# A graph network's top-p attention: the spread of the logits from key sums, a bounded count, search points by ScalarE and VectorE, logits of step 0 at other places

**Profiler page.** How to read it: one execution, slowest core, us unless ns; L and a number is a source line. 1 busy time by engine, 2 the same in 40 slices (tenths; PEclk the granted TensorE clock), 3 DMA queues, 4 the chain that set the end, 5 groups by cost and what they waited for, 6 DMA issues and landing times.

```text
span 3218.9 us, 40854 instructions
## 1 busy us (share of the span) xinstructions
PE 2982.8 (93%) x12036; PEld 2080.2 (65%) x12036; DVE 2580.1 (80%) x7750; ACT 2382.0 (74%) x2920; POOL 1338.4 (42%) x2143
## 2 busy tenths in 40 slices
PE   5799954999999999889999999999999999999997
PEld 3688843887788877654446666666666666666665
DVE  3577788777777777635629999999999999999995
ACT  4777743777777777738548888888888888888881
POOL 0676671777667766403521222322322322323223
PEclk8999987999999999999999999999999999999999
DMA  4221110121211121020011111111111111111110
GB/s 148 78 70 62 60 39 28 57 63 58 63 60 57 58 65 57 14 73 18 24 54 48 57 52 57 57 50 57 57 50 58 53 52 60 50 57 56 50 56 27
DMA packets 126024, 177.81 MB, mean 55 GB/s; under 512 B 13232, under 2 KB 60144, under 8 KB 125680
## 3 DMA queue, kind: packets, MB, share of 16 engines
q1 hardware_dynamic: 124896, 173.98, 17.2%
q10 hardware_dynamic: 784, 0.23, 0.0%
HBM read 157.38 MB, written 16.78 MB: 54 GB/s over the span
## 4 chain that ended last, share of the span: by engine, by line
DVE 42%; ACT 18%; issue 17%; PE 14%; POOL 7%; DMA 0%; DVEq 0%; ACTq 0%; POOLq 0%; SPq 0%
ACT dump L648 10%; DVE scratch L1223 6%; DVE scratch L1183 5%; DVE shared L1188 4%; DVE scratch L1142 4%; PE acc L843 4%; POOL minus L436 4%; ACT probs L625 4%; DVE probs L1025 3%; PE sx L820 3%; PE sx L894 2%; PE acc L894 2%; DVE shared L1197 2%; DVE shared L1195 2%; ACT xt L670 1%
## 5 line engine op out<-in xcount | busy, mean ns | idle before, releaser
L648 ACT ACTIVATE dump<-probs,minus 128x4096 int8<-128x4096 f32 x320 | 1184.7, 3702 | 201.7 <-POOL minus L436 201.2
L843 PE MATMUL acc<-nodes,xt 128*128 128x256 f32 x4096 | 986.7, 383 | 71.5 <-ACT xt L670 67.3
L843 PEld LDWEIGHTS acc<-nodes,xt 128*128 128x128 f32 x4096 | 770.0, 191 | 299.1 <-ACT xt L670 104.3
L820 PE MATMUL sx<-big,adj_ring 128*128 128x512 f32 x2048 | 917.5, 594 | 9.4 <-DVE parts L1044 8.2
L820 PEld LDWEIGHTS sx<-big,adj_ring 128*128 128x128 f32 x2048 | 372.0, 190 | 401.3 <-issue 387.1
L670 ACT ACTIVATE xt<-tr 128x512 f32<-128x512 f32 x512 | 297.7, 591 | 358.9 <-PE tr L832 334.8
L820 PE MATMUL sx<-nodes,adj_ring 128*128 128x257 f32 x2048 | 486.6, 383 | 16.9 <-DMA adj_ring<-adj_t_dram 16.3
L820 PEld LDWEIGHTS sx<-nodes,adj_ring 128*128 128x128 f32 x2048 | 374.5, 191 | 67.8 <-DMA adj_ring<-adj_t_dram 15.2
L832 PE MATMUL tr<-ident,probs 128*128 128x128 f32 x2048 | 308.8, 274 | 79.1 <-DVE small L1334 79.0
L414 POOL TENSOR_TENSOR parts<-adj_ring 128x256 f32<-128x256 f32 x256 | 310.6, 1213 | 167.3 <-DVE probs L1000 76.7
L1025 DVE TENSOR_SCALAR_CACHE_REDUCE probs<-logits 128x1024 f32<-128x1024 f32 x256 | 305.1, 1221 | 56.9 <-PE logits L807 55.1
(11 more groups left out here) (284 smaller groups left out, 3746.4 us busy)
## 6 DMA issues: line engine op xcount, KB each, us to landing
adj_ring<-adj_t_dram SPq DMA_DIRECT2D x512, 256.0 KB, 2.7
q_dram<-probs SPq DMA_DIRECT2D x32, 256.0 KB, 2.5
q_tile<-q_dram SPq DMA_DIRECT2D x64, 128.0 KB, 2.7
nodes<-x_in_dram SPq DMA_DIRECT2D x4, 1024.0 KB, 10.6
base_dram<-parts SPq DMA_DIRECT2D x32, 128.0 KB, 1.7
parts<-base_dram SPq DMA_DIRECT2D x32, 128.0 KB, 2.2
x_in<-x_in_dram SPq DMA_DIRECT2D x32, 128.0 KB, 2.0
out_dram<-x_in SPq DMA_DIRECT2D x32, 128.0 KB, 2.9
```

The lines of the kernel that those rows point to most:

```text
L648: act.activation(dump[:, :], probs[:, b, :], func, bias=minus[:, e:e + 1], accum_out=into[:, b, e:e + 1]).then_inc(passes_done, 1)
L820: ins = nc.tensor.matmul(sx[:, 0:width], adj_ring[:, k % RING, c, :], src[:, ch, 0:width], start=ch == 0, stop=ch == T - 1)
L843: ins = nc.tensor.matmul(acc[:, 0:D], xt[:, k % 2, j * P:(j + 1) * P], nodes[:, ch, 0:D], start=ch == 0, stop=ch == T - 1)
```

**Starting point.**

| | before |
|---|---|
| time, median of 3 runs | 3219.94 us (3219.05 to 3221.55) |
| profiled execution, its own time | 3220.73 us |
| its span | 3218.9 us |
| TensorE busy (matmuls) | 2982.8 us, 93% |
| VectorE busy | 2580.1 us, 80% |
| ScalarE busy | 2382.0 us, 74% |
| GpSimd busy | 1338.4 us, 42% |

**Reference program.**

```python
Rf = S / clip(S.sum(axis=1, keepdims=True), 1e-12)
Rb = S / clip(S.sum(axis=0), 1e-12)[:, None]
Z = 0; Xf = Xb = Xa = h
for s in range(2):
    logits = (Xa @ W1) @ W2 @ (Xa @ W3).T          # 4096 x 4096
    # per row: the fewest largest softmax weights whose sum reaches 0.9
    # are kept, ties by index; the others go to zero
    A = softmax(where(keep, logits, -inf))
    Xf, Xb, Xa = Rf @ Xf, Rb @ Xb, A @ Xa
    Z = Z + Xf @ U1[s] + Xb @ U2[s] + Xa @ U3[s]
out = x + layernorm(h + Z) * gamma + beta
```

**Modification.**

1. The spread of a row's logits, from which the first point is guessed, came from two exponentials over the row, one of them at half the temperature. Now it comes from the mean logit: VectorE sums the keys (`sum_keys`), TensorE multiplies each query tile with that sum (`key_mean`, two matmuls of two columns, behind the last batch of a tile), and ScalarE reads the result (`read_means`). A tile has 5 passes in step 0 in place of 6, and 7 in step 1 in place of 8.
2. In step 0 ScalarE works out the second point, as it did in step 1, and VectorE the last one (`newton`, now a function of VectorE). GpSimd only adds columns, and begins sooner.
3. `isolate` has 5 rounds of 8 in step 0 in place of 4, and NEAR is 0.8 there and multiplies the point in place of the upper end.
4. The logits of step 0 stand behind batches 1 and 4 (k of 0 and 3) in place of 3 and 6.
5. In the first projection nodes are normalised a part ahead, and queries are loaded one tile sooner. The order of VectorE's groups follows that.

```diff
-ROUNDS_OF_8 = (4, 6)
+ROUNDS_OF_8 = (5, 6)
...
-NEAR = 0.6
+NEAR = (0.8, 0.6)
...
-PASSES = tuple(2 + 2 * n for n in POINTS)
-PASS_AT = ((0, 1, 2, 3, 5, 6), (0, 1, 2, 3, 4, 5, 6, 7))
+PASSES = tuple(1 + 2 * n for n in POINTS)
+SHARE = (0.95, 0.9)
+PASS_AT = ((0, 2, 3, 4, 5), (0, 1, 2, 3, 4, 5, 6))
...
-LOGITS_AFTER = (2, 5)
+LOGITS_AFTER = ((0, 3), (2, 5))
...
+PASS_IN_V = {v: tuple((0, k) for k in (2 * v - 4, 2 * v - 3) if k < PASSES[1]) for v in range(2, 6)}
+PASS_IN_V.update({6 + k: ((1, k),) for k in range(PASSES[1])})
...
-                    if remain > 3:
-                        sp.wait_ge(logits_full, t * LCH + (T * s * LCH + LCH))
-                        load_q(t + 3, b)
+                    if t == 0:
+                        sp.wait_ge(logits_full, T * s * LCH + LCH)
+                        load_q(3, 0)
+                    if remain > 4:
+                        sp.wait_ge(logits_full, (t + 1) * LCH + (T * s * LCH + LCH))
+                        load_q(t + 4, (b + 1) % BUFS)
...
-            def newton(u, b, e):
-
-                goal, mass, move, slope, grow = (step[:, k:k + 1] for k in range(5))
...
-            def tile0(t, b, last=False):
-                if not last:
-                    add_columns(t + LEADS[0], range(5))
-                    newton(t + 2, (b + 2) % BUFS, 0)
-                    add_columns(t + LEADS[0], range(5, NPIECE))
-                    newton(t + 2, (b + 2) % BUFS, 1)
...
-            pool.wait_ge(q_done, NGROUP)
...
+            pool.wait_ge(wq_full, 1)
+            pool.wait_ge(affine_ready, PARTS)
+            for u in range(1, T):
+                add_columns(u, range(NPIECE))
...
-                if g % 2 == 0 and g // 2 + 1 < PARTS:
-                    normalise(g // 2 + 1)
+                if g + 1 < PARTS:
+                    normalise(g + 1)
...
+            def read_means(nth, first, n):
+
+                act.wait_ge(mean_full, nth)
+                act.activation(means[:, 2 * first:2 * first + 2 * n], means_at[:, 0:2 * n], ACT.Copy).then_inc(mean_read, 1)
+
+            read_means(1, 0, BUFS)
...
                 if k == 0:
                     act.wait_ge(negmax_ready, t + (T * s + 1))
-                    q(act.activation(half, negmax[:, b:b + 1], ACT.Copy, scale=0.5))
-                    if not isinstance(t, int) or t + s > 0:
-                        act.wait_ge(passes_done, done)
-                    act.activation(dump[:, :], probs[:, b, :], ACT.Exp, bias=half, scale=-0.5,
-                                   accum_out=z_half).then_inc(passes_done, 1)
-                elif k == 1:
-                    act.wait_ge(passes_done, done)
                     act.activation(probs[:, b, :], probs[:, b, :], ACT.Exp, bias=negmax[:, b:b + 1], scale=-1.0,
                                    accum_out=z).then_inc(passes_done, 1)
                     act.wait_ge(passes_done, done + 1)
-                    q(act.activation(guess[:, 0:2], sums[:, b, :], ACT.Ln, scale=1.0 / N))
-                    q.mark(act.activation(spread, guess[:, 1:2], ACT.Identity, scale=-2.0, bias=log_z))
+                    q(act.activation(log_z, z, ACT.Ln, scale=1.0 / N))
+                    q(act.activation(gain, means[:, 2 * b:2 * b + 1], ACT.Identity, scale=1.0 / N, bias=negmax[:, b:b + 1]))
+                    q.mark(act.activation(spread, gain, ACT.Identity, scale=-1.0, bias=log_z))
                     q(act.activation(neg_log_z, log_z, ACT.Identity, scale=-1.0, bias=fixed[:, 1:2]))
-                    q(act.activation(log_spread, spread, ACT.Ln, scale=1.0, bias=fixed[:, 0:1]))
+                    q(act.activation(log_spread, spread, ACT.Ln, scale=SHARE[s] / 2, bias=fixed[:, 0:1]))
                     q.mark(act.activation(root, log_spread, ACT.Exp, scale=0.5))
                     q(act.activation(rate, log_spread, ACT.Exp, scale=0.5, bias=neg_log_z))
                     q(act.activation(lead, root, ACT.Identity, scale=-QUANTILE, bias=log_z))
+                    q.mark(act.activation(point0, spread, ACT.Identity, scale=SHARE[s], bias=lead))
+                    q(act.activation(points[:, b, 0:1], spread, ACT.Exp, scale=SHARE[s], bias=lead))
+                    q.mark(act.activation(minus[:, 0:1], points[:, b, 0:1], ACT.Copy, scale=-1.0))
+                    q.mark(act.activation(next1, root, ACT.Identity, scale=-2 * P_NUC / DENSITY, bias=point0))
                     if s:
-                        q.mark(act.activation(point0, spread, ACT.Identity, scale=2.0, bias=lead))
-                    q(act.activation(points[:, b, 0:1], spread, ACT.Exp, scale=2.0, bias=lead))
-                    q.mark(act.activation(minus[:, 0:1], points[:, b, 0:1], ACT.Copy, scale=-1.0))
-                    if s:
-                        q.mark(act.activation(next1, root, ACT.Identity, scale=-2 * P_NUC / DENSITY, bias=point0))
                         q.mark(act.activation(next2, root, ACT.Identity, scale=-4 * P_NUC / DENSITY, bias=point0))
                     q.wait()
                 else:
                     act.wait_ge(passes_done, done)
-                    if s == 0 and e and k % 2 == 0:
-                        act.wait_ge(point_set, t + 1)
-                    func, into = ((ACT.Relu, relus), (ACT.Sign, signs))[k % 2]
+                    func, into = ((ACT.Sign, signs), (ACT.Relu, relus))[k % 2]
                     act.activation(dump[:, :], probs[:, b, :], func, bias=minus[:, e:e + 1],
                                    accum_out=into[:, b, e:e + 1]).then_inc(passes_done, 1)
-                    if s and k % 2 and e < 2:
+                    if k % 2 == 0 and e < POINTS[s] - 1:
                         log_next = (next1, next2)[e]
                         point = points[:, b, e + 1:e + 2]
+                        aim = 2 + e if s else 5
...
+                        if k == 0 and 0 < t < T - 2:
+                            read_means(s * (T - 2) + t + 1, (b + 2) % BUFS, 1)
...
+            def key_mean(s, b, place):
+
+                into = means_at[:, 2 * place:2 * place + 2]
+                pe.wait_ge(key_summed, s + 1)
+                nc.tensor.matmul(into, q_tile[:, b, 0, :], key_sum[:, :], start=True, stop=False)
+                return nc.tensor.matmul(into, q_tile[:, b, 1, :], key_sum[:, :], start=False, stop=True)
+
+            def first_means(s):
+                for u in range(BUFS):
+                    pe.wait_ge(q_loaded[u], 16 + loads(u, s) * 16)
+                    ins = key_mean(s, u, u)
+                ins.then_inc(mean_full, 1)
...
-                        if remain > 3 and k in LOGITS_AFTER:
-                            logit_rows(s, t + 3, b, nth + 1, LOGITS_AFTER.index(k))
-
+                        if k + 1 == NTB and remain > 3:
+                            pe.wait_ge(q_loaded[b], (nth + 1) * 16 + loads(b, s) * 16)
+                            key_mean(s, b, 0).then_inc(mean_full, 1)
+                        if remain > 3 and k in LOGITS_AFTER[s]:
+                            logit_rows(s, t + 3, b, nth + 1, LOGITS_AFTER[s].index(k))
...
+                    if u == 0 and half:
+                        first_means(0)
...
+                dve.wait_ge(k_done, G + 1)
+                seq.mark(v.reduce_sum(key_sums[:, g:g + 1], k_stack[:, kcols].bitcast(F32), AX_X))
+
+            def sum_keys():
+
+                seq.wait()
+                seq(v.reduce_sum(key_sums[:, NGROUP:NGROUP + 1], key_sums[:, 0:NGROUP], AX_X))
+                v.tensor_copy(key_sum[:, :], key_sums[:, NGROUP:NGROUP + 1].to_broadcast([P, 2])).then_inc(key_summed, 1)
...
+                def newton(b, q):
+
+
+                    near, excess, grow = points[:, b, 1:2], at_points[:, 0, 1:2], points[:, b, 2:3]
+                    q(v.scalar_tensor_tensor(out=way, in0=near, scalar=AIMS[0][1], in1=excess, op0=ALU.mult, op1=ALU.add))
+                    q(v.tensor_scalar(way, way, rates[:, b:b + 1], 1.0, ALU.mult, ALU.add))
+                    q(v.tensor_scalar(way, way, 0.0, 2.0, ALU.max, ALU.min))
+                    q(v.scalar_tensor_tensor(out=way, in0=way, scalar=0.5, in1=way, op0=ALU.mult, op1=ALU.mult))
+                    q(v.tensor_scalar(way, way, 0.5, near, ALU.add, ALU.mult))
+                    q.mark(v.tensor_scalar(grow, way, BELOW_1, None, ALU.min))
+
                 def place_cut(point, q):
 
 
-                    v.tensor_scalar(new[:, 0:1], hi[:, 0:1], 0.9995, point, ALU.mult, ALU.min)
-                    q(v.scalar_tensor_tensor(out=spare, in0=hi[:, 0:1], scalar=NEAR * 8 * ROUNDS_OF_8[s], in1=hi[:, 1:2],
+                    q(v.tensor_scalar(new[:, 0:1], hi[:, 0:1], 0.9995, point, ALU.mult, ALU.min))
+                    least_left = hi[:, 0:1] if s else new[:, 0:1]
+                    q(v.scalar_tensor_tensor(out=spare, in0=least_left, scalar=NEAR[s] * 8 * ROUNDS_OF_8[s], in1=hi[:, 1:2],
                                              op0=ALU.mult, op1=ALU.add))
                     q(v.tensor_scalar(spare, spare, 0.0, hi[:, 0:1], ALU.is_ge, ALU.mult))
...
```

(82 more changed lines are left out.)

**After the run.** The kernel now needs 5.7% less time.

| | before | after |
|---|---|---|
| time, median | 3220.18 us (4 runs, 3219.05 to 3221.55) | 3036.01 us (4 runs, 3034.77 to 3037.89) |
| ratio to before | | 0.9428, 95% interval 0.9412 to 0.9445 |
| span of the profiled execution | 3218.9 us | 3032.8 us |

The change is 5.7% faster, 184 us. Forecast were 109 us, and 3036 us lies under the range.

A forecast was written before the change was run, and what follows sets the result against it. TensorE was taken to bound both attention steps: 3220 - 50 (copies) - 12 (start) + 20 (matmuls) + 4 (key sums) - 71 (branch) = 3111 us, 8 times in 10 between 3085 and 3195.

The forecast's parts named there:

- 50 of the 65.3 us in which TensorE waits for ScalarE's copies: Step 0: copies of the transposed tile come in time once ScalarE has less work; 50 of 65.3 us of waiting go.
- ScalarE's extra pass and its wait of 201 us for GpSimd: Step 0: removing the half-temperature exponential (3709 ns a tile) and GpSimd's Newton point (201.2 us of idle passes) makes copies timely.
- the fifth round as mere load under TensorE: Step 0: VectorE's Newton point and fifth round, some 2 us a tile, stay under TensorE.
- The visit to the branch, 71 us for one: Step 0: five rounds and the wider limit likeliest avoid the resolving branch, 71 us off; entered once, about 3182 us.
- Moving the logits, taken as a help to the copies: Step 0: logits cover batch 0, with the exponential and its guesses, so copies come in time; within the 50 us.
- The matmuls for the mean logit, 64 pairs taken at 20 us: TensorE: 64 added pairs of two-column matmuls with unhidden weight loads cost 24 us, some covered, so 20 us.
- Step 1, where nothing was expected: Step 1: TensorE, busy 1191.72 of 1200 us, bounds it, so the removed ScalarE pass (3.7 us a tile) buys nothing.
- The start, 12 us: Start: column sums can begin early, so most of TensorE's 16.3 us wait for adjacency pieces goes, 12 us off.
- The key sums, 4 us of cost: The two projection stages: summing the keys adds about 4 us.

**Why the prediction fell short.**

**The main causes of the measured 184 us, where 109 were forecast, are two, and one was priced right.** First, in step 0 a tile takes 35.17 us in place of 37.90, worth 74 us over 27 tiles: TensorE multiplies each of a tile's 8 batches only when ScalarE has copied it to SBUF, three of these copies came late in every tile, and in these 27 tiles none does now. Second, the branch that resolves rows beyond the count isn't entered any more, worth 72 us. The rest is 22 us at the start, 8 at the end of step 0, 9.5 in step 1 and 1 between the steps.

**The step that failed is the size of the term "50 of the 65.3 us in which TensorE waits for ScalarE's copies".** The direction was right, and so was the idle time itself: these waits, 65.3 us before, are 8.8 us after, 56.5 us less. What the term put at nothing is what a late copy costs TensorE beside its idle time. One tile before, of which TensorE is busy 35.77 of 37.90 us (the first two figures; the granted clock is the 1.00), and its three batches with a late copy; the other batches take 1.89 us:

```profile
603.30:641.20 37.90, 35.77 (x179) 30.26 (x178) 28.64 (x78) 29.13 (x32) 26.39 (x44) 1.00 0.19 60
...
615.12 2.00 PE L843 MATMUL acc<-nodes,xt 128*128 128x256 f32 x8
...
634.97 2.00 PE L843 MATMUL acc<-nodes,xt 128*128 128x256 f32 x8 [0.26 <-ACT xt L670]
...
639.14 2.00 PE L843 MATMUL acc<-nodes,xt 128*128 128x256 f32 x8 [1.74 <-ACT xt L670]
```

With a sixth pass put back into the changed kernel three copies in a tile came only just in time: TensorE was idle for 0.03 us, and yet the tile grew by 0.84 us, 0.27 us or a little more for each. The period of each kernel comes out as a sum: 34.97 us, 0.2 us for the two matmuls added in the changed kernels, TensorE's idle time, and 0.27 us for each late batch:

| kernel | idle | late batches | sum | measured tile |
|---|---|---|---|---|
| before | 2.13 | 3 | 37.91 | 37.90 |
| before, second point worked out by ScalarE | 1.31 | 2 | 36.82 | 36.81 |
| before, wider bound of the count | 0.13 | 1 | 35.37 | 35.37 |
| changed | 0 | 0 | 35.17 | 35.17 |
| changed, logits put back | 0.32 | 1 | 35.76 | 35.72 |
| changed, sixth pass put back | 0.03 | 3 | 36.01 | 36.00 |

The 34.97 us are the changed kernel's period less the 0.2 us, and the 0.27 us are from the run with the sixth pass; the other rows test them. So the late copies cost 2.13 + 0.81 us a tile, 79 us in 27 tiles, and with the 8 us at the end of step 0 some 87 us, where 50 were taken off. That is about half of the 75 us by which the forecast fell short; the others are step 1 (15 us, its added matmuls apart), the start (10), the added matmuls (7), the key sums (5) and the branch (1).

**Why the copies were late** the forecast had in part. It took off ScalarE's extra pass and its wait of 201 us for GpSimd, but not seen was that this wait was a collision. GpSimd's last instruction for the second point, one value a partition, took 4.55 us because it began together with VectorE's pass over 4096 values that masks a tile, within 0.01 us of it in 28 of the 32 tiles; in the other four it took 0.29 us. ScalarE waited 6.68 us for it, its later passes and copies came late, with them GpSimd's last point, and with that VectorE's next tile, so that the two met again in the next tile. With nothing but the wider bound of the count put into the kernel before, the two no longer met (VectorE's pass began 1.2 us behind GpSimd's instruction, which took 0.29 us each time) and the tile fell from 37.9 to 35.4 us, the kernel to 3081.5 us: 138.5 of the 184 us, visit included. The forecast took the fifth round as mere load under TensorE. That run changed rounds and limit together; that the later start of VectorE's pass (23.52 us behind its first instruction for the tile in place of 22.15) parted them is read from the timelines and not isolated, and what brings the two starts together to 0.01 us is not shown. In the changed kernel GpSimd works out no point, so there is no such meeting.

The Trainium skill, page SBUF — State Buffer, section "SBUF: two separate sides", has VectorE and GpSimd share one port pair, held for a whole instruction by whichever began first, where a VectorE instruction has two inputs in SBUF and the GpSimd one reads SBUF. The trace agrees on the meeting: the masking pass reads its tile twice, took 4.47 us, and GpSimd's instruction of 0.29 us took 4.55 us beside it. Which of the two began first can't be told from starts 0.01 us apart.

**The visit to the branch, 71 us for one: right.** That tile took 109.7 us in place of 37.9, 71.8 more. The reason, a wider bound of the count, was right as well, but it holds only together with the points: the old bound put back into the changed kernel brought two visits and 134 us; the new bound in the kernel before took its one away; but with the new bound in the changed kernel and the second point worked out by GpSimd's formula from the new guess there were three. A bound of a count holds for the points that it was tried with.

**Moving the logits, taken as a help to the copies: right,** and 0.55 us a tile: with them put back alone the changed kernel took 3051.1 us, and one copy a tile came late again.

**The removed pass, and the point taken off GpSimd.** Neither alone gives the period. With the pass back the tile is 36.0 us; in the kernel before with only the point moved to ScalarE it is 36.8, since the point's small operations (1.9 us) lengthen a run of work that ScalarE already had ahead of one copy; with the pass away and GpSimd's point kept it is 35.2, but GpSimd and VectorE didn't meet there. What is measured is each arrangement; the gains of single parts don't add up.

**The matmuls for the mean logit, 64 pairs taken at 20 us: too much.** In step 1 the first tiles before, where TensorE alone sets the pace, take 48.53 us and the tiles after 48.73 us: 0.2 us a pair, 13 us for 64.

**Step 1, where nothing was expected: 9.5 us were gained** in spite of those 0.2 us. The forecast took TensorE for the limit there, but VectorE, busy 1153.5 of 1200 us and waiting for nobody, was it for most tiles before (49.1 us against TensorE's 48.5). It was busy about 47.2 us a tile before and 46.4 us after, and after it is VectorE that waits for TensorE's logits. One instruction doesn't explain this: the pass that cuts the row took 5037 ns on average before and 4564 ns after, but with the count's bound alone changed it took 4485 ns and step 1 still kept its 49.2 us, with VectorE busy 47.2 us a tile; there a small instruction just ahead of the pass took 608 ns in place of 149. What all kernels with the new search have in step 1 is the 48.73 us; which part of the search brings it is not isolated.

**The start, 12 us: too little,** it was 22. The first mask reached TensorE at 133.4 us in place of 152.5. The wait for adjacency pieces (16.3 us) went, as forecast, and 13.6 us of waiting for that mask took its place; five passes for the first tile and normalising a part ahead may account for the rest; neither was tried apart. **The key sums, 4 us of cost: not seen,** projection and values together were 1 us shorter.

**What to carry to other kernels.**

Where engines run in a round, price a change by the period of the round: take the distance of one instruction from tile to tile, and the least that the bounding engine needs. The idle rows of that engine understate it: each late operand cost 0.27 us here beside its row. Look at the longest durations of the smallest instructions; a one-element operation of 4.5 us on GpSimd names the VectorE instruction that it meets, and a shift of either by a microsecond may be worth more than the work removed: here 2.5 us a tile were gained with more work on VectorE. Where a rare branch costs as much as two tiles, count its visits before and after every change of the guess, also of one that looks equivalent.

**What the runs showed of the hardware.**

- A GpSimd instruction on one value a partition takes 0.29 us, and 4.55 us when it begins with a VectorE pass of 4.47 us that reads SBUF twice; in the kernel before the two began within 0.01 us of each other in 28 of 32 tiles of step 0, at 37.9 us a tile in place of the 35.4 us without the meeting.
- A batch of 8 matmuls on 128x256 moves the chain on by 1.73 us in a stream and by 2.00 us where its operand comes only just in time, at the same granted clock of 1.00 and without an idle row.
- Two matmuls of two columns, with weight loads of 0.19 us each, cost a TensorE that is never idle 0.2 us a pair (tiles of 48.73 us in place of 48.53).
